# Hats of three taps in two transfers to all 128 partitions, in a four-stage image kernel on one Trainium2 core

## The chip, the cores and the metric

The kernel runs on one core of a Trainium2 chip. The metric is the device time of one execution in microseconds (us), lower is better; runs are compared by their median. The core's engines are TensorE (PE, with its weight loads PEld), VectorE (DVE), ScalarE (ACT), GpSimd (POOL) and SyncE (SP, which here only issues DMA transfers). They run in parallel, each in the order of its own program, and wait for one another at semaphores.

## The reference

Input: 16 images of 64 channels and 16 x 16 pixels, float32. Four stages follow one another; weights and shapes are fixed.

```
x = x + softmax(q k^T / 8) v            # L0: attention between the 64 channels of an image
om = conv3x3(x, w_off)                  # L1: deformable convolution, 9 taps k
py, px = pixel + tap k + offset_k(pixel);  mask = sigmoid(...)
sampled_k = mask * bilinear(x, py, px)  # 0 outside the image
x = relu(batchnorm(sum_k W_k sampled_k))
x = x + Wp softmax(q k^T / 8) v         # L2: attention between the 256 pixels
y = depthwise3x3(norm(x));  o = sum over 4 directions of conv1d_5(y) * sigmoid(G y)
x = x + Wf o;  z = norm(x)              # L3
x = x + W2 (a * sigmoid(g)),  a, g = W1 z
```

## The kernel before

Two images make a pair: 2 x 64 channels fill the 128 partitions, and there are eight pairs, n = 1 to 8. All matmuls are float32. A step of a pair is written as name.n, for example `qk.1`; each engine's program is a written list of such steps (the table `PLAN`, walked by `walk`), and the lists set the order of everything. In the PE list `@m2` or `@p1` names the PSUM bank that a step takes.

The bilinear sampling is made a matrix product. For an offset coordinate p the weight of grid line i is max(0, 1 - |p - i|), a "hat". DVE subtracts the grid (`dist`), ACT takes the absolute value (`abs`), DVE subtracts 1 and clamps at 0 (`hat`) and multiplies the y hats by the mask (`hat_y`). PE transposes the hats (`tr0` to `tr2`, three taps each), ACT copies them out of PSUM and writes them to HBM (`put`, 96 rows of 512 floats: for each tap 16 y rows and 16 x rows, over the 2 x 256 pixels of the pair). SP reads them back spread over partitions (`get0` to `get8`, a tap each): a partition stands for a source pixel (half an image's 256 in two halves), so each needs the row of its y and the row of its x. For a tap, `wt` (128 partitions x 2 x 512 floats) gets the y rows in two transfers of 64 partitions each, and `xe` gets the x rows for partitions 0 to 63 alone, since partitions 64 to 127 need the same ones. ACT copies these to the upper half (`d0` to `d8`, line 712), DVE multiplies (`w0` to `w8`, line 868), and PE multiplies the product by `w_x`, the image already multiplied by the tap's weights (`wx0` to `wx2`), adding up nine taps in one bank `cv` (`s0` to `s8`, line 497). After s8 comes `relu`, and then L2 (`qk2`, `v2`, `logit`, `max`, `exp`, `nrm`, `et`, `av`, `x3`) and L3 (`st1`, `ln1`, `dw`, `y`, `gs`, `gate`, `scan`, `prod`, `fuse`, `x4`, `st2`, `ln2`, `ff`, `u`, `ff2`, `out`, `store`). `ln1` and `ln2` get their scale and shift from five small operations on GpSimd (lines 1009 to 1018).

`xe` and `wt` are a ring of nine slots, a tap each; a get waits until the tap nine before has been sampled, and for the first of three taps until the rows are in HBM.

`warm` and `hot` are filler matmuls of PE on zeros (lines 375 and 381): `WARM` at the start, `HOT` after the last `relu`. The numbers in these tables say how many.

## Time and profile before

| | us |
|---|---|
| median of 3 runs | 281.18 (280.73 to 282.88) |
| the profiled execution, its own time | 282.63 |
| its span, first to last instruction | 280.8 |
| busy: PE / DVE / ACT / POOL | 252.6 / 204.7 / 184.1 / 53.3 |
| weighting on DVE, first to last start | 36.3 to 228.5 |
| mean granted clock of PE | 0.981 |

All rows come from the profiled execution. An engine's busy time is the union of its instructions; "idle before, releaser" is how long the engine sat idle just before an instruction, and whose semaphore ended that. A DMA share of 1.0 means that the 16 DMA engines had a packet in work all the time; GB/s is what these packets moved.

### The profile page before, as it was taken

Reading aid. Unit: us, or ns where it says so; the run is one execution under the profiler, and the core shown is the slowest. Engines: PE = TensorE matmul, PEld = TensorE weight load, DVE = VectorE, ACT = ScalarE, POOL = GpSimd, SP = SyncE. Lnnn points to the kernel's source line nnn. Section 1 sums busy time; section 2 is a strip of 40 time slices with the busy share of each in tenths; the row PEclk is TensorE's granted clock in tenths of the full one; section 3 lists DMA queues with packets and bytes.
Section 4 is the critical chain, followed back from the end, with each engine's and each line's share of the span. In section 5 each row is a group of like instructions: output and inputs, shape, how many; then the busy total and the mean of one; then the engine's idle time right before and its main releaser. Section 6 shows DMA issues by size and latency. Waiting matters only on the chain.

```text
span 280.8 us, 7247 instructions
## 1 busy us (share of the span) xinstructions
PE 252.6 (90%) x2796; PEld 167.5 (60%) x2796; DVE 204.7 (73%) x353; ACT 184.1 (66%) x391; POOL 53.3 (19%) x99
## 2 busy tenths in 40 slices
...
DMA  7505999999999999999999999999999300000000
GB/s 233 204 0 176 242 284 272 322 245 287 280 294 270 240 297 267 241 304 281 258 259 251 248 247 268 268 283 253 244 259 256 110 19 22 2 2 0 9 30 19
DMA packets 22881, 56.47 MB, mean 201 GB/s; under 512 B 4160, under 2 KB 6464, under 8 KB 22720
## 3 DMA queue, kind: packets, MB, share of 16 engines
...
## 4 chain that ended last, share of the span: by engine, by line
PE 51%; DVE 17%; ACT 13%; issue 9%; POOL 8%; ACTq 0%; DVEq 0%; POOLq 0%
PE ps_cv L497 11%; PE ps_quad L579 5%; PE ps_quad L482 5%; PE ps_m L444 5%; DVE sb_wt L868 5%; POOL sb_sc L1012 2%; PE ps_quad L571 2%; PE ps_m L467 2%; PE ps_quad L601 2%; ACT sb_xe L712 2%; PE ps_m L559 2%; DVE sb_b_max L875 2%; PE ps_m L511 2%; ACT sb_gates L774 2%; PE ps_quad L536 2%
## 5 line engine op out<-in xcount | busy, mean ns | idle before, releaser
L868 DVE TENSOR_TENSOR sb_wt<-sb_wt,sb_xe 128x1024 f32<-128x1024 f32 x72 | 87.9, 1233 | 11.7 <-ACT sb_xe L712 11.5
L497 PE MATMUL ps_cv<-sb_wt,sb_w_x 128*64 128x256 f32 x576 | 74.9, 388 | 5.3 <-DVE sb_wt L868 4.4
L497 PEld LDWEIGHTS ps_cv<-sb_wt,sb_w_x 128*64 128x64 f32 x576 | 40.2, 138 | 27.5 <-DVE sb_wt L868 7.9
L712 ACT ACTIVATE sb_xe<-sb_xe 64x512 f32<-64x512 f32 x72 | 44.8, 627 | 3.4 <-ACT sb_hats L686 1.6
L1009 POOL TENSOR_SCALAR sb_sc<-sb_mv 128x1 f32<-128x1 f32 x16 | 9.8, 612 | 116.6 <-DVE sb_mv L940 64.1
L910 DVE SCALAR_TENSOR_TENSOR sb_dw_acc<-sb_z_pad,sb_par,sb_dw_acc 128x256 f32<-128x256 f32 x56 | 23.0, 479 | 6.8 <-ACT sb_dw_acc L762 6.8
L482 PE MATMUL ps_quad<-sb_par,sb_x 64*128 64x256 f32 (+1 forms) x192 | 24.3, 378 | 0.8 <-ACT sb_w_x L703 0.6
L1002 POOL COPY sb_x<-sb_x_pad 128x256 f32<-128x256 f32 x8 | 6.3, 787 | 92.6 <-PE ps_quad L482 57.4
L774 ACT ACTIVATE sb_gates<-ps_quad,sb_gate_bh 128x512 f32<-128x512 f32 x16 | 10.1, 681 | 17.0 <-PE ps_quad L579 17.0
L703 ACT ACTIVATE sb_w_x<-ps_quad 128x1024 f32<-128x1024 f32 (+1 forms) x24 | 19.0, 807 | 3.0 <-PE ps_quad L482 1.8
L482 PEld LDWEIGHTS ps_quad<-sb_par,sb_x 64*128 64x128 f32 x192 | 16.7, 197 | 6.8 <-issue 5.7
L579 PE MATMUL ps_quad<-sb_y_pad,sb_par 32*64 32x256 f32 x640 | 20.4, 383 | 0.3 <-issue 0.3
L847 DVE TENSOR_TENSOR sb_dist<-ps_m,sb_grid 128x1152 f32<-128x1152 f32 x8 | 10.8, 1355 | 11.8 <-PE ps_m L455 11.8
L741 ACT ACTIVATE sb_b_exp<-ps_quad,sb_b_neg 128x256 f32<-128x256 f32 x32 | 14.8, 471 | 5.1 <-DVE sb_b_neg L878 4.8
L381 PE MATMUL ps_cv<-sb_idle 128*64 128x512 f16 x144 | 17.9, 396 | 0.0
L444 PE MATMUL ps_m<-sb_x_pad,sb_par 128*64 128x128 f32 x288 | 17.5, 272 | 0.4 <-DVE sb_x_pad L838 0.4
L579 PEld LDWEIGHTS ps_quad<-sb_y_pad,sb_par 32*64 32x64 f32 x640 | 14.0, 129 | 5.7 <-issue 3.4
L444 PEld LDWEIGHTS ps_m<-sb_x_pad,sb_par 128*64 128x64 f32 x288 | 16.4, 136 | 0.9 <-DVE sb_x_pad L838 0.4
L686 ACT ACTIVATE sb_hats<-ps_m 96x512 f32<-96x512 f32 x24 | 13.6, 590 | 5.2 <-PE ps_m L467 4.4
L467 PE MATMUL ps_m<-sb_par,sb_hat 128*96 128x128 f32 x96 | 13.9, 279 | 1.9 <-ACT sb_hats L686 1.4
L1012 POOL TENSOR_TENSOR sb_sc<-sb_sc,sb_half 128x1 f32<-128x1 f32 x16 | 14.4, 897 | 1.3
L467 PEld LDWEIGHTS ps_m<-sb_par,sb_hat 128*96 128x96 f32 x96 | 9.7, 126 | 7.7 <-issue 6.5
...
## 6 DMA issues: line engine op xcount, KB each, us to landing
sb_wt<-hat_rows SPq DMA_DIRECT2D x144, 256.0 KB, 10.3
sb_xe<-hat_rows SPq DMA_DIRECT2D x72, 128.0 KB, 9.7
hat_rows<-sb_hats ACTq DMA_DIRECT2D x24, 192.0 KB, 7.8
...
sb_x_in<-in_x SPq DMA_DIRECT2D x8, 128.0 KB, 6.0
out_y<-sb_x_in SPq DMA_DIRECT2D x8, 128.0 KB, 1.7
...
sb_par<-in_par SPq DMA_DIRECT2D x1, 192.0 KB, 3.1
```

Of the source, the lines that this page charges most:

```text
L381: nc.tensor.matmul(cv[columns_of(t), :], idle[:, columns_of(t)], idle[:, :], start=True, stop=True)
L444: mm = nc.tensor.matmul(ma[C * h:C * (h + 1), 0:P], par_sb[:, a + 2 * OM * t:a + 2 * OM * (t + 1)], x1_pad[n % 2][:, r:r + HALF_ROWS, t % ...
L467: mm = nc.tensor.transpose(ma[0:ROWS, at:at + P], hat[:, 2 * h + b, axes, :], ident)
L482: mm = nc.tensor.matmul(pair[:, 512 * b + PIX * h:512 * b + PIX * h + k], x1[n % 2][r, 2 * h:2 * (h + 1), :, :], par_sb[r, a:a + k], start ...
L497: mm = nc.tensor.matmul(cv[C * b:C * (b + 1), 0:PIX], w_x[n % 2][:, b, h, k, :], wt[slot(n, k)][:, h, PIX * b:PIX * (b + 1)], start=(k == ...
L579: mm = nc.tensor.matmul(quad[columns_of(d), 512 * i:512 * i + PIX], par_sb[r, a:a + C], rows, start=(j == 0), stop=(j == KS - 1))
L703: nc.scalar.activation(w_x[n % 2][:, :, :, t0:t1, :].rearrange("p b h t c -> p b h (t c)"), held(f"wx{c}", n)[:, :].rearrange("p (b h q) - ...
L712: nc.scalar.activation(xe[i][C:P, :], xe[i][0:C, :], ACT.Copy).then_inc(ev("dup_ok"), 1)
L774: last = nc.scalar.activation(gates[:, s, :, :], of_half(1, s), ACT.Tanh, bias=gate_bh[:, s:s + 1], scale=0.5)
L868: nc.vector.tensor_tensor(wt[i][:, :, :], wt[i][:, :, :], xe[i][:, :].unsqueeze(1).to_broadcast([P, HALVES, 2 * PIX]), ALU.mult)\
L910: nc.vector.scalar_tensor_tensor(out=sum_of, in0=dw_source(t), scalar=col("dw_w", t), in1=sum_of, op0=ALU.mult, op1=ALU.add).then_inc(ev(f ...
L1012: nc.gpsimd.tensor_tensor(scl[:, 1:2], scl[:, 0:1], half[:, :], ALU.pow).then_inc(ev(rstd_ok), 1)
```

## The change

The HBM layout of the hats puts the three taps of a group innermost: 48 y rows (16 lines x 3 taps), then 48 x rows. So the rows of one line for three taps are contiguous, 6 KB. A get is now a group of three taps in two transfers, each to all 128 partitions: `xe` 128 x 3 x 512 and `wt` 128 x 2 x 3 x 512 floats. The ring has four slots of three taps. ACT's copies are gone. The partition order of the source pixels changes with it (runs of eight image rows in place of four), which shows in `x1` and in the reads.

```diff
-RING = 9
+SLOTS = 4
-HOT = {1: 15, 2: 5, 3: 11, 4: 9, 5: 10, 6: 4, 7: 10, 8: 8}
-WARM = {1: 5, 2: 3, 3: 3, 4: 2, 5: 3, 6: 2}
+HOT = {1: 2, 2: 6, 3: 8, 4: 5, 5: 8, 6: 11, 7: 8, 8: 8}
+WARM = {1: 5, 2: 3, 3: 3, 4: 2, 5: 1}
-        hat = sb("hat", [P, 4, AXES, H])
+        hat = sb("hat", [P, 4, GROUPS, 2, H * OF_GROUP])
-        xe = [sb(f"xe{i}", [P, 2 * PIX]) for i in range(RING)]
-        wt = [sb(f"wt{i}", [P, HALVES, 2 * PIX]) for i in range(RING)]
+        xe = [sb(f"xe{i}", [P, OF_GROUP, 2 * PIX]) for i in range(SLOTS)]
+        wt = [sb(f"wt{i}", [P, HALVES, OF_GROUP, 2 * PIX]) for i in range(SLOTS)]
...
-            def get(k):
-                def step(n):
-                    g, t = divmod(k, OF_GROUP)
-                    if t == 0:
-                        sp.wait_ge(rows_out[n % 2][g], 16 * ((n + 1) // 2))
-                    wait_past(sp, ev("smp_mm"), tap(n, k) - RING)
-                    i, a = slot(n, k), 2 * H * t
-                    sp.dma_start(xe[i][0:C, :], rows[n - 1, g, a + H:a + 2 * H, :].unsqueeze(1)
-                                 .to_broadcast([W, RUN, 2 * PIX])).then_inc(slot_x[i], 16)
-                    for j in range(2):
-                        sp.dma_start(wt[i][C * j:C * (j + 1), :, :].rearrange("p h q -> p (h q)"),
-                                     rows[n - 1, g, a + H // 2 * j:a + H // 2 * (j + 1), :].rearrange("(y h) q -> y (h q)", h=HALVES)
-                                     .unsqueeze(0).to_broadcast([W, RUN, HALVES * 2 * PIX])).then_inc(slot_in[i], 16)
+            def get(g):
+                def step(n):
+                    sp.wait_ge(rows_out[n % 2][g], 16 * ((n + 1) // 2))
+                    wait_past(sp, ev("smp_mm"), OF_GROUP * (group(n, g) - SLOTS))
+                    i = slot(n, g)
+                    sp.dma_start(xe[i][:, :, :].rearrange("p t q -> p (t q)"),
+                                 rows[n - 1, g, ROWS // 2:ROWS, :].rearrange("(x t) q -> x (t q)", t=OF_GROUP).unsqueeze(1)
+                                 .to_broadcast([W, HALF_ROWS, OF_GROUP * 2 * PIX])).then_inc(slot_in[i], 16)
+                    sp.dma_start(wt[i][:, :, :, :].rearrange("p h t q -> p (h t q)"),
+                                 rows[n - 1, g, 0:ROWS // 2, :].rearrange("(y k) q -> y (k q)", y=HALF_ROWS).unsqueeze(0)
+                                 .to_broadcast([W, HALF_ROWS, HALVES * OF_GROUP * 2 * PIX])).then_inc(slot_in[i], 16)
                 return step
...
-            def dup(k):
-                def step(n):
-                    i = slot(n, k)
-                    act.wait_ge(slot_x[i], filled(n, k) // 2)
-                    nc.scalar.activation(xe[i][C:P, :], xe[i][0:C, :], ACT.Copy).then_inc(ev("dup_ok"), 1)
-                return step
...
-                    dve.wait_ge(slot_in[i], filled(n, k))
-                    dve.wait_ge(ev("dup_ok"), tap(n, k))
-                    nc.vector.tensor_tensor(wt[i][:, :, :], wt[i][:, :, :],
-                                            xe[i][:, :].unsqueeze(1).to_broadcast([P, HALVES, 2 * PIX]), ALU.mult)\
+                    g, t = divmod(k, OF_GROUP)
+                    i = slot(n, g)
+                    dve.wait_ge(slot_in[i], 2 * filled(n, g))
+                    nc.vector.tensor_tensor(wt[i][:, :, t, :], wt[i][:, :, t, :],
+                                            xe[i][:, t, :].unsqueeze(1).to_broadcast([P, HALVES, 2 * PIX]), ALU.mult)\
...
-                nc.scalar.activation(hat[:, :, :, :].rearrange("p g a i -> p (g a i)"),
-                                     dist[:, :, :, :].rearrange("p g a i -> p (g a i)"), ACT.Abs)\
+                nc.scalar.activation(hat[:, :, :, :, :].rearrange("p j g a (i t) -> p (j g) t (a i)", t=OF_GROUP),
+                                     dist[:, :, :, :].rearrange("p j (g t a) i -> p (j g) t (a i)", t=OF_GROUP, a=2), ACT.Abs)\
...
+            def msk_step(n):
+                pool.wait_ge(ev("tanh_ok"), n)
+                wait_past(pool, ev("hat_y_ok"), n - 1)
+                nc.gpsimd.tensor_scalar(msk1[:, :, :], msk[:, :, :], 1.0, 1.0, ALU.add, ALU.mult).then_inc(ev("msk_ok"), 1)
```

Smaller edits: the mask's + 1 goes from DVE's `hat_y` to GpSimd (`msk`, above), and `hat_y` becomes a plain product; the maximum of L2 comes negated out of the reduction, so its separate negation (line 878) goes, and the scale 1/8 moves into q; the shift of `ln1` and `ln2` takes one operation where it took two, so each norm has four on GpSimd; `nrm`, `prod` and `u` write over one of their inputs in place of a tile of their own.

All five lists are written anew. What bears on the text below is shown at three places. The names are tiles; the digit behind `xe`, `wt` is the slot, `quad` holds the banks p0 and p1.

SP, the first gets. Before:

```order
L324 DMA sb_x_in7<-in_x 128x256
L333 DMA sb_xe0<-hat_rows 64x1x512
L336 DMA sb_wt0<-hat_rows 64x1x1024 x2
L333 DMA sb_xe1<-hat_rows 64x1x512
L336 DMA sb_wt1<-hat_rows 64x1x1024 x2
L333 DMA sb_xe2<-hat_rows 64x1x512
L336 DMA sb_wt2<-hat_rows 64x1x1024 x2
```

and of the change:

```order
L318 DMA sb_x_in7<-in_x 128x256
L325 DMA sb_xe0<-hat_rows 128x1x1536
L328 DMA sb_wt0<-hat_rows 128x1x3072
L325 DMA sb_xe1<-hat_rows 128x1x1536
L328 DMA sb_wt1<-hat_rows 128x1x3072
```

What were nine transfers of 64 partitions for three taps (one L333 and two L336 each) are two of 128.

ACT, where the hats of pair 2 are made. Before, with the copies of `xe`:

```order
L712 ACTIVATE sb_xe0<-sb_xe0 64x512
L693 DMA hat_rows<-sb_hats00 96x512
L693 DMA hat_rows<-sb_hats01 96x512
L686 ACTIVATE sb_hats02<-ps_m0 96x512
L671 ACTIVATE sb_msk<-ps_m1 128x36
L712 ACTIVATE sb_xe1<-sb_xe1 64x512
L693 DMA hat_rows<-sb_hats02 96x512
L678 ACTIVATE sb_hat<-sb_dist 128x1152
L712 ACTIVATE sb_xe2<-sb_xe2 64x512
L649 ACTIVATE sb_at0<-ps_m2 64x128
```

and of the change, from the first pair's hats on:

```order
L678 ACTIVATE sb_hats00<-ps_m1 96x512
L663 ACTIVATE sb_msk<-ps_m2 128x36
L685 DMA hat_rows<-sb_hats00 96x512
L678 ACTIVATE sb_hats01<-ps_m0 96x512
L685 DMA hat_rows<-sb_hats01 96x512
L670 ACTIVATE sb_hat<-sb_dist 128x12x3x32
L678 ACTIVATE sb_hats02<-ps_m2 96x512
L685 DMA hat_rows<-sb_hats02 96x512
L641 ACTIVATE sb_at1<-ps_m1 64x128
L657 ACTIVATE sb_off0<-ps_m0,sb_par 128x128
L650 ACTIVATE sb_mix1<-ps_m0 64x64 x2
```

The copies are gone, and nothing takes their places.

PE, from the last sampling (s8.8) on. Before:

```order
L497 MATMUL ps_cv<-sb_wt8,sb_w_x0 64x256 x4
L547 MATMUL ps_m1<-sb_par,sb_b_nrm1 128x128 x4
L511 MATMUL ps_m2<-sb_x22,sb_par 64x256 x4
L559 MATMUL ps_m1<-sb_e_t10,sb_v21 64x256
L559 MATMUL ps_m1<-sb_e_t11,sb_v21 64x256
L559 MATMUL ps_m1<-sb_e_t10,sb_v21 64x256
L559 MATMUL ps_m1<-sb_e_t11,sb_v21 64x256
L523 MATMUL ps_m0<-sb_pv_w,sb_x22 64x128 x4
L536 MATMUL ps_quad<-sb_k20,sb_q20 128x256 x4
L381 MATMUL ps_cv<-sb_idle 64x512 x30
L547 MATMUL ps_m1<-sb_par,sb_b_nrm0 128x128 x4
L571 MATMUL ps_quad<-sb_y_pad,sb_par 128x256 x4
```

and of the change:

```order
L488 MATMUL ps_cv<-sb_wt3,sb_w_x0 64x256 x8
L580 MATMUL ps_m2<-sb_conv,sb_fuse_h 64x256 x4
L502 MATMUL ps_m0<-sb_x22,sb_par 64x256 x4
L514 MATMUL ps_m2<-sb_pv_w,sb_x22 64x128 x4
L373 MATMUL ps_cv<-sb_idle 64x512 x4
L527 MATMUL ps_quad<-sb_k20,sb_q20 128x256 x4
L373 MATMUL ps_cv<-sb_idle 64x512 x12
L592 MATMUL ps_quad<-sb_z2,sb_par 128x256 x4
L373 MATMUL ps_cv<-sb_idle 64x512 x16
L538 MATMUL ps_m2<-sb_par,sb_b_exp0 128x128 x4
L538 MATMUL ps_m0<-sb_par,sb_b_exp0 128x128 x4
L601 MATMUL ps_m2<-sb_ff_g,sb_ff2_h 64x256 x2
```

The gate and scan of pair 6 (L571, with L579 behind it) stood behind s8.8 and now stand ahead of it, with et1.7 and av.7; ff.5 (L592) and ff2.5 (L601) now stand behind it, and fewer fillers (`sb_idle`).

## Rows read from the trace of the kernel before

**Rows 1.** Page, parts 1 and 2: busy time by engine; DMA's busy tenths in 40 slices.

```profile
PE 252.6 (90%) x2796; PEld 167.5 (60%) x2796; DVE 204.7 (73%) x353; ACT 184.1 (66%) x391; POOL 53.3 (19%) x99
...
DMA  7505999999999999999999999999999300000000
```

**Rows 2.** Windows, three stages: us, each engine's busy us (count), PEclk, DMA share, GB/s.

```profile
0.00:36.30 36.30, 33.16 (x367) 24.10 (x368) 17.46 (x41) 17.93 (x47) 5.70 (x14) 1.00 0.60 173
36.30:230.90 194.60, 176.05 (x1913) 119.25 (x1909) 162.64 (x258) 144.39 (x300) 38.91 (x60) 0.98 0.99 255
230.90:280.80 49.90, 43.34 (x524) 24.18 (x520) 24.59 (x56) 21.77 (x44) 8.68 (x25) 0.96 0.04 12
```

**Rows 3.** Page, part 6: DMA issues; count, KB each, median us to landing.

```profile
sb_wt<-hat_rows SPq DMA_DIRECT2D x144, 256.0 KB, 10.3
sb_xe<-hat_rows SPq DMA_DIRECT2D x72, 128.0 KB, 9.7
hat_rows<-sb_hats ACTq DMA_DIRECT2D x24, 192.0 KB, 7.8
```

**Rows 4.** DMA issues of the window from 44 to 60 us.

```profile
sb_wt<-hat_rows SPq DMA_DIRECT2D x16, 256.0 KB, 14.0
```

**Rows 5.** Windows, as rows 2: input loads; hats with writes; hats alone.

```profile
8.00:10.00 2.00, 1.73 (x26) 1.52 (x26) 1.18 (x3) 0.33 (x2) 0.12 (x1) 1.00 0.94 363
40.00:44.00 4.00, 3.75 (x44) 2.30 (x42) 3.92 (x9) 1.83 (x5) 0.00 (x0) 1.00 1.06 366
200.00:219.00 19.00, 17.43 (x222) 11.75 (x218) 17.05 (x29) 14.22 (x31) 3.82 (x7) 1.00 1.04 254
```

**Rows 6.** Groups by line and form: busy us, mean ns | idle before and its releasers.

```profile
L868 DVE TENSOR_TENSOR sb_wt<-sb_wt,sb_xe 128x1024 f32<-128x1024 f32 x72 | 87.9, 1233 | 11.7 <-ACT sb_xe L712 11.5
...
L712 ACT ACTIVATE sb_xe<-sb_xe 64x512 f32<-64x512 f32 x72 | 44.8, 627 | 3.4 <-ACT sb_hats L686 1.6 <-issue 0.3
...
L381 PE MATMUL ps_cv<-sb_idle 128*64 128x512 f16 x144 | 17.9, 396 | 0.0
...
L375 PE MATMUL ps_cv<-sb_idle 128*64 128x512 f16 x36 | 6.5, 450 | 1.2 <-DVE sb_idle L962 1.2
...
L860 DVE SCALAR_TENSOR_TENSOR sb_hat<-sb_msk,sb_hat 128x576 f32<-128x576 f32 x8 | 6.0, 752 | 0.0
...
L878 DVE TENSOR_SCALAR sb_b_neg<-sb_b_max 128x4 f32<-128x4 f32 x8 | 1.4, 171 | 0.3
```

**Rows 7.** Waits of PE from 36 to 231 us: us in total, times, longest.

```profile
PE ps_cv L497 <- DVE sb_wt L868: 4.4, 6, 1.9
PE ps_m L559 <- ACT sb_e_t L750: 3.6, 3, 2.5
PE ps_quad L536 <- ACT sb_conv L781: 3.0, 2, 1.6
PE ps_m L467 <- ACT sb_hats L686: 1.4, 1, 1.4
```

**Rows 8.** Timeline of SP, the first get: start us, us, what.

```profile
23.67 0.61 SPq L333 DMA_DIRECT2D sb_xe<-hat_rows  x1
```

**Rows 9.** Timeline of PE from 228 us on (first, filler, gs.8 and last rows).

```profile
230.18 1.03 PE L497 MATMUL ps_cv<-sb_wt,sb_w_x 128*64 128x256 f32 x8
...
258.11 3.07 PE L381 MATMUL ps_cv<-sb_idle 128*64 128x512 f16 x18
261.11 1.15 PE L571 MATMUL ps_quad<-sb_y_pad,sb_par 64*128 64x256 f32 x8
...
277.53 0.65 PE L610 MATMUL ps_m<-sb_ff_u,sb_ff_h 128*64 128x256 f32 x4 [0.24 <-DVE sb_ff_u L944]
```

**Rows 10.** Timeline of DVE from 224 us on: depthwise taps and y of pair 8.

```profile
253.95 2.85 DVE L910 SCALAR_TENSOR_TENSOR sb_dw_acc<-sb_z_pad,sb_par,sb_dw_acc 128x256 f32<-128x256 f32 x7
...
257.11 0.41 DVE L918 TENSOR_TENSOR sb_y_pad<-sb_dw_acc 128x256 f32<-128x256 f32 x1
```

**Rows 11.** Timeline of GpSimd (POOL), the last layer norm's first operation.

```profile
271.99 0.19 POOL L1009 TENSOR_SCALAR sb_sc<-sb_mv 128x1 f32<-128x1 f32 x1 [11.73 <-DVE sb_mv L940]
```

More of the change, by code:

```diff
@@ L73 @@
[L73 to L77 removed]
+        warm.1 qk.1@m0 warm.2 attn.1@m0 warm.3 qk.2@m1 at.1@m0 qk.3@m2 mix.1@m1 attn.2@m0 attn.3@m2 x1.1@m1 warm.4
@@ new lines @@
+        s7.4 av.3@m0 s8.4 tr0.7@m1 fuse.2@m2 qk2.4@m1 wx0.6@p0 wx1.6@p1 v2.4@m0 s0.5 s1.5 s2.5 logit.4@p1 wx0.7@p0
+        tr1.7@m1 s3.5 tr2.7@m1 s4.5 s5.5 et0.4@m0 ff.1@p1 et1.4@m0 s6.5 av.4@m0 s7.5 s8.5 ff2.1@m1 wx2.6@p1 qk2.5@m0
+        v2.5@m1 gs.3@p0+p1 tr0.8@m0 s0.6 s1.6 tr2.8@m1 logit.5@p0 wx2.7@p1 fuse.3@m1 s2.6 tr1.8@m0 s3.6 ff.2@p1 wx2.8@p0
+        et1.5@m0 et0.5@m2 wx1.7@p1 ff2.2@m0 av.5@m2 s4.6 wx1.8@p1 s5.6 s6.6 s7.6 s8.6 qk2.6@m2 v2.6@m0 gs.4@p0+p1 s0.7
+        s1.7 s2.7 logit.6@p0 ff.3@p1 fuse.4@m0 wx0.8@p1 ff2.3@m2 s3.7 et0.6@m0 et1.6@m2 gs.5@p0+p1 av.6@m2 s4.7 s5.7
@@ L78 @@
+        s6.7 s7.7 s8.7 fuse.5@m2 v2.7@m0 qk2.7@m1 s0.8 s1.8 logit.7@p0 ff.4@p1 s2.8 s3.8 ff2.4@m0 et0.7@m1 gs.6@p0+p1
+        s4.8 et1.7@m2 s5.8 s6.8 av.7@m2 s7.8 s8.8 fuse.6@m2 qk2.8@m0 v2.8@m2 hot.1 logit.8@p0 hot.2 ff.5@p1 hot.3
+        et0.8@m2 et1.8@m0 ff2.5@m2 av.8@m0 ff.6@p1 hot.4 gs.7@p0+p1 ff2.6@m0 hot.5 gs.8@p0+p1 fuse.7@m0 hot.6 fuse.8@m0
+        ff.7@p0 hot.7 ff2.7@m0 ff.8@p0 hot.8 ff2.8@m0
     """,
     "act": """
-        attn.1 at.1 mix.1 attn.2 attn.3 at.2 halve.1 off.1 wx0.1 prep.1 wx2.1 tanh.1 abs.1 wx1.1 mix.2 at.3 tr0.1 tr1.1
@@ L91 @@
-        wx0.7 wx1.7 v2.5 d4.6 q2.5 ln1.4 k2.5 dw.4 gate.3 d5.6 scan.3 d6.6 tr0.8 d7.6 put0.8 d8.6 ff.2 exp0.5 d0.7
-        exp1.5 d1.7 tr1.8 tr2.8 d2.7 ln2.3 et0.5 et1.5 d3.7 put1.8 put2.8 d4.7 wx1.8 relu.6 wx0.8 ff.3 ln1.5 d5.7 dw.5
-        d6.7 gate.4 d7.7 scan.4 q2.6 k2.6 d8.7 v2.6 wx2.7 d0.8 d1.8 gate.5 d2.8 scan.5 ln2.4 d3.8 relu.7 wx2.8 d4.8
-        exp0.6 exp1.6 q2.7 k2.7 d5.8 et0.6 d6.8 ff.4 et1.6 ln2.5 d7.8 exp0.7 ff.5 d8.8 v2.7 et0.7 exp1.7 ln1.6 dw.6
-        relu.8 et1.7 q2.8 k2.8 v2.8 exp0.8 exp1.8 ln1.7 et0.8 dw.7 gate.6 et1.8 scan.6 gate.7 scan.7 ln1.8 dw.8 ln2.6
```

221 lines of the change are left out of this document (109 added, 112 removed).

## The prediction

> **What bounds the kernel now.** I read the page first, then the same trace in three stages, then the DMA queues, then the waits, then the end of the program.
>
> The page [rows 1]: TensorE (PE) is busy 90% of the span, VectorE (DVE) 73%, ScalarE (ACT) 66%. The DMA line is more telling: 9 in every slice from the fifth to the thirty-first, then almost nothing. So two thirds of the span run with full DMA engines, and PE is nearly full as well.
>
> The stages [rows 2]: 36.3 us until the first weighting (the product of y hats and x hats), 194.6 us until the last sampling matmul, 49.9 us of tail. PE's busy time is 33.16, 176.05 and 43.34 us. In the middle PE idles 194.6 - 176.05 = 18.5 us and the DMA share is 0.99. So in the middle two resources are full at once: PE at 90%, the DMA engines at 99%.
>
> The DMA queues: 144 transfers of 256 KB and 72 of 128 KB carry the hats, 46,080 KB = 47.2 MB, and 24 of 192 KB (4.7 MB) write them out [rows 3]. Every hat transfer goes to 64 partitions. A median one issued between 44 and 60 us lands 14 us after its issue [rows 4], because so much is queued ahead of it. When hats run alone (200 to 219 us) the engines are full (1.04) and move 254 GB/s; the loads at the start, which fill all 128 partitions, move 363 GB/s at a share of only 0.94 [rows 5]. So "full" doesn't mean "at the rate the engines can reach".
>
> The waits: DVE waits 11.5 us for ScalarE's copies of x hats, which in turn wait for transfers [rows 6]. The four longest of PE's waits in the middle are 4.4 us on the weighting and 3.6, 3.0 and 1.4 us, together 8.0, on results of ACT [rows 7].
>
> **The change part by part.**
>
> *Transfers.* A group of three taps now takes 128 x 1536 and 128 x 3072 floats: 128 x 4608 x 4 B = 2.36 MB, where three taps took 3 x 640 KB = 1.97 MB. 24 groups: 56.6 MB, 9.4 MB more. With the 4.7 MB of writes 61.3 MB must pass after the first get at 23.7 us [rows 8]. At the old rate, taken as the 255 GB/s of the middle [rows 2], that is 240 us; at the 363 GB/s of the full-width loads [rows 5] it is 169 us. These are the two ends for the cost I can't see: no row shows a 128-partition hat transfer, nor all engines reading the same rows of HBM at full width. I take the upper rate, because the one thing that separates the 254 from the 363 in the rows, apart from that shared reading, is the width of the destination, and the change mends the width. The packets point the same way: where the writes (which don't land in SBUF) are mixed in, at 40 to 44 us, the sum is 366 GB/s [rows 5], so the engines can do it.
>
> [...]
>
> At 169 us the last hats land near 193 us, long before PE wants them. Transfers cease to bind. They'd bind again below 61.3/(222 - 5 - 23.7) = 317 GB/s, where 222 us is about the new end of sampling (below).
>
> *ScalarE's copies.* 72 x 627 ns, 44.8 us of ACT [rows 6], go. ACT's share in the middle falls from 144.4/194.6 = 74% to about (144.4 - 44.8)/187 = 53%. No copy was itself the bound, the DMA was; but each result that PE waits for on ACT (8.0 of the 18.5 us at least) stood in a queue with nine copies a pair. Abs now writes with a stride; I cost that at nothing, since ACT has 47% of its time free and works a pair ahead there.
>
> *VectorE.* The weighting is the same 128 x 1024 product, 72 x 1233 ns [rows 6]. The separate negation of the maximum goes: 8 x 0.17 = 1.4 us. hat_y stays near its 752 ns; below it could be 600, above 1200, 8 times, beside work for a later pair. The depthwise taps no longer alternate between the two accumulators. Seven alternating ones take 2.85 us [rows 10]; one after another on one accumulator each can't start before the last has ended, 7 x 0.48 (the 2.85 us less six overlaps) = 3.4 us and a little, so 0.5 us a pair, 4 us in all, at most 1 us a pair. DVE ends near 204.7 - 1.4 + 4 = 207 us, of which 207 - 24.6 (its tail, [rows 2]) = 182 lie before the last sampling: 82% of 223 us. It reached 17.05 of 19 us, 90%, before [rows 5]. It doesn't bind.
>
> *GpSimd.* Eight mask additions appear (0.19 us for a column by the nearest row [rows 11]; I allow up to three times that), beside the clamp of the hats on DVE, whose neighbour hat_y takes 752 ns, which covers them; if not, 0.6 us per pair on a chain that runs a pair ahead. Both layer norms lose one of five small operations: alone 0.19 us [rows 11] and a gap of 0.08, twice in pair 8's chain, 0.5 us.
>
> *PE.* The matmuls are the same. Before the end of sampling PE had 33.16 + 176.05 = 209.2 us, of which 6.5 fillers [rows 2, 6], so 202.7 of work. Behind it 43.34 - 17.9 (the hot fillers) = 25.4 us of work follow. In the new order gs.6, et1.7 and av.7 stand before the last sampling and ff.5, ff2.5 behind it. gs takes 3.5 us (261.11 to the end of the scans near 264.6, [rows 9]); the other two and the two that take their place about cancel (four transposes and four matmuls of 64 x 256 against four of 128 x 256 and two of 64 x 256). So 3.5 us move ahead: 202.7 + 3.5 + 14/18 x 6.5 = 211.3 us before the end of sampling.
>
> *PE's idle time.* 3.1 us in the first stage stay. Of the 18.5 in the middle I take half, 9 us: the 4.4 us on the weighting should go and some of the 8.0 on ACT, but the order is fixed and each wait that goes uncovers another. The bounds are 0 and 18.5. Sampling ends at 211.3 + 3.1 + 9 = 223 us, against 231.2 [rows 9].
>
> *The tail.* Before: 280.8 - 231.2 = 49.6 us, and the rows show why it is not shorter: gs.6 and gs.7 stand before pair 8's attention and convolution, and gs.8 starts at 261.1 us though its input was ready at 257.5 [rows 10], behind 3.07 us of fillers [rows 9]. In the new order I follow pair 8 with the durations of the old tail (the 38 PE, 46 DVE and 49 ACT rows of its timeline, of which [rows 9 to 11] are some). Microseconds from the end of sampling: relu, fuse.6, qk2 2.4; q, k, logit, maximum 5.8; exp 7.9 (behind ln2.5 of ACT); normalised 9.8; transposed, copied, av 12.3; x3, statistics, GpSimd's 1.4 us 15.0; ln1, depthwise, y 20.0; gs 24.1; gate, scan, product 27.9; fuse, statistics, ln2 32.1; ff to u 35.4; ff2, out, store 38.7. With 1.3 us of slips: 40 us, 9.6 less. A third of that is order alone.
>
> **Sum.** 223 + 40 = 263 us of span. The profiled run gave 282.63 us beside its span of 280.8, the median of the runs is 281.18; so median and span differ by 0.4 us, and I say 264 us.
>
> **Rivals.**
>
> *Waits move, little is won in the middle.* All 18.5 us of PE's idle time come back: 211.3 + 3.1 + 18.5 = 233, and the tail slips by 2 more: 275 us. For it: every engine walks a fixed order, and DVE's share rises. Against it: DMA and ACT, which ended or fed most waits, have room. Its upper end is no change, 280 us.
>
> *Nearly gapless PE.* Idle 2 us in the middle: 216 + 39 = 255.5 us. For it: PE was busy 17.43 of 19 us even under the old bound [rows 5]. Against it: DVE would need 182 of 216 us from the very start, 84%, and 90% once weighting has begun.
>
> *The DMA engines stay the bound, now with more bytes: slower.* What holds the hats at 254 GB/s is not the width but that all 16 engines read the same few rows of HBM at a time, which the new transfers still do. Then 61.3/0.255 = 240 us, the last group lands at 264, three weightings and samplings and the tail follow: 264 + 5 + 40 = 309 us. The point from which it decides: at 289 GB/s the last group lands at 236 us and the kernel takes its old 281; below that it is slower. The place to see it is the DMA line, 9 throughout to slice 34. For it: nothing in the rows shows a shared read at full rate. Against it: 366 GB/s with the writes mixed in [rows 5] shows neither the engines nor HBM as a whole at their end at 254.
>
> *The ring doesn't do what it says:* four slots of three taps free only when all three are sampled, so a slot's refill comes later than with nine single ones. At 2.36 MB/363 GB/s = 6.5 us per group and three groups ahead that is covered; at 254 GB/s it merges with the rival above.
>
> **How the numbers follow.** Forecast 264 (its own range 257 to 270) 0.55; waits move 0.24, of it 0.04 in no change; nearly gapless 0.10; DMA bound 0.11. Faster by over 1%, about what a measurement of this kernel can tell from no change: 0.55 + 0.20 + 0.10 = 0.85; within 1% 0.04; slower 0.11. The range 254 to 280 leaves out the DMA case and little else.
>
> **What would show it.** Right: DMA rates over 330 GB/s while hats run, DMA digits below 9 or gaps between groups, hats landing well under 14 us after issue, no DVE wait on transfers, sampling ended near 223 us, a tail near 40 us, ACT near 140 us busy. Wrong: a DMA line of 9 with 250 to 290 GB/s and DVE waiting for sb_wt; or PE idle still near 18 us before the end of sampling; or a tail over 45 us. If DVE's products run longer than 1233 ns beside the denser transfers, the middle falls with it.

## The result

The kernel after takes 318.66 us, median of 4 runs (311.79 to 325.23); the kernel before took 281.06 us beside it (4 runs, 280.73 to 282.88). The ratio is 1.113, 95% interval 1.1011 to 1.1249: 11% slower, where 264 us was forecast. This ratio counts of the kernel after only the two executions within 1.5% of its fastest (311.79 and 314.67 us), which is why it lies below 318.66/281.06. The profiled execution below is the longest of the four, 325.23 us at a span of 323.2.

**The page of the kernel after**, parts 1 and 2: busy time by engine, DMA's busy tenths in 40 slices (here 8.1 us each) and what they moved. It answers to [rows 1].

```profile
PE 266.5 (82%) x2756; PEld 169.6 (52%) x2756; DVE 206.6 (64%) x345; ACT 143.1 (44%) x320; POOL 42.3 (13%) x95
...
DMA  7409999999999999999999999999999999100000
GB/s 230 150 26 226 254 224 268 279 283 268 274 281 235 237 218 229 273 253 220 226 236 241 251 232 238 256 282 230 230 236 242 257 229 226 42 1 18 18 2 32
```

PE and DVE have fallen to 82% and 64% of the span: no engine is the bound. The DMA line is 9 until slice 34, at 218 to 283 GB/s: the picture that the prediction gave for its rival with the DMA bound, and not the 330 GB/s of the forecast.

**The same three stages** as [rows 2] (to the first weighting, to the last sampling, tail):

```profile
0.00:45.80 45.80, 39.43 (x398) 27.54 (x400) 20.13 (x47) 21.72 (x55) 8.65 (x22) 0.93 0.69 181
45.80:283.30 237.50, 192.49 (x1966) 123.15 (x1964) 164.84 (x252) 101.61 (x225) 24.34 (x49) 0.91 0.98 240
283.30:323.20 39.90, 34.58 (x402) 18.93 (x398) 21.66 (x49) 19.75 (x40) 9.29 (x24) 0.99 0.05 15
```

The middle grew from 194.6 to 237.5 us and moves 240 GB/s. The first weighting starts 9.5 us later, but no wait for a transfer is shown before it. About half of the delay is the new order: VectorE's list now has `dist` and `hat` of pair 3 ahead of it, and with fast transfers (run 1 below) or half the bytes (run 8) it still starts about 4.5 us later than before, at 40.8 to 40.9 us. In the rest of the delay PE stood still for 2.16 us without a wait that the profile shows ("issue"), and then had a granted clock of 0.65 from 36.3 to 45 us, where run 1 has 1.00:

```profile
35.93 2.29 PE L473 MATMUL ps_quad<-sb_par,sb_x 64*128 64x64 f32 x10 [2.16 <-issue]
```

The tail is 10.0 us shorter. PE's granted clock is 0.91 in the middle (0.98 before), where it now idles between samplings.

**Waits** of DVE and PE for the whole span, and the **transfers** of part 6, which answer to [rows 7] and [rows 3]:

```profile
DVE sb_wt L855 <- DMA sb_wt<-hat_rows: 50.0, 18, 4.4
```

```profile
PE ps_cv L488 <- DVE sb_wt L855: 30.2, 16, 5.2
```

```profile
sb_wt<-hat_rows SPq DMA_DIRECT2D x24, 1536.0 KB, 32.7
sb_xe<-hat_rows SPq DMA_DIRECT2D x24, 768.0 KB, 25.7
hat_rows<-sb_hats ACTq DMA_DIRECT2D x24, 192.0 KB, 13.1
```

DVE waited on no transfer before (its 11.5 us were for ScalarE's copies, [rows 6]); now it waits 50 us for wt, and PE waits 30 us for its products, where it had waited 4.4 ([rows 7]). **Groups** by line, answering to [rows 6]:

```profile
L855 DVE TENSOR_TENSOR sb_wt<-sb_wt,sb_xe 128x1024 f32<-128x1024 f32 x72 | 84.8, 1219 | 50.1 <-DMA sb_wt<-hat_rows 50.0
...
L896 DVE SCALAR_TENSOR_TENSOR sb_dw_acc<-sb_z_pad,sb_par,sb_dw_acc 128x256 f32<-128x256 f32 x56 | 25.7, 482 | 5.9 <-ACT sb_dw_acc L751 3.5
...
L670 ACT ACTIVATE sb_hat<-sb_dist 128x1152 f32<-128x1152 f32 x8 | 14.4, 1794 | 4.4 <-PE ps_m L458 2.8
```

Two groups of the kernel before that were not shown, the depthwise taps and Abs:

```profile
L910 DVE SCALAR_TENSOR_TENSOR sb_dw_acc<-sb_z_pad,sb_par,sb_dw_acc 128x256 f32<-128x256 f32 x56 | 23.0, 479 | 6.8 <-ACT sb_dw_acc L762 6.8
```

```profile
L678 ACT ACTIVATE sb_hat<-sb_dist 128x1152 f32<-128x1152 f32 x8 | 9.3, 1160 | 0.0
```

Two questions follow. Why does a transfer to 128 partitions pass at 240 GB/s? And what would the kernel take if it passed faster?

### The profile page after: what moved, and what is told of

It reads as the page before. It is cut to its first block, busy times and chain, and to the rows that moved or that the text cites. A ratio compares the mean times of both kernels' runs of the same rounds, so it can differ in the third digit from the quotient of the medians.

```text
span 323.2 us, 6876 instructions
## 1 busy us (share of the span) xinstructions
PE 266.5 (82%) x2756; PEld 169.6 (52%) x2756; DVE 206.6 (64%) x345; ACT 143.1 (44%) x320; POOL 42.3 (13%) x95
## 2 busy tenths in 40 slices
DMA packets 12511, 65.88 MB, mean 204 GB/s; under 512 B 1472, under 2 KB 3776, under 8 KB 9280
## 3 DMA queue, kind: packets, MB, share of 16 engines
q1 hardware_dynamic: 9792, 60.73, 75.9%
## 4 chain that ended last, share of the span: by engine, by line
DMA 54%; PE 26%; DVE 7%; issue 4%; ACT 3%; POOL 3%; SPq 1%; ACTq 0%; DVEq 0%; POOLq 0%
DMA sb_wt<-hat_rows 50%; PE ps_cv L488 6%; DMA hat_rows<-sb_hats 5%; DVE sb_wt L855 3%; PE ps_quad L570 3%; PE ps_m L436 3%; PE ps_quad L473 2%; PE ps_quad L562 2%; PE ps_quad L592 1%; PE ps_m L382 1%; PE ps_m L458 1%; PE ps_m L601 1%; PE ps_m L538 1%; PE ps_cv L367 1%; POOL sb_sc L1017 1%
## 5 line engine op out<-in xcount | busy, mean ns | idle before, releaser
L855 DVE TENSOR_TENSOR sb_wt<-sb_wt,sb_xe 128x1024 f32<-128x1024 f32 x72 | 84.8, 1219 | 50.1 <-DMA sb_wt<-hat_rows 50.0
L488 PE MATMUL ps_cv<-sb_wt,sb_w_x 128*64 128x256 f32 x576 | 82.8, 424 | 33.2 <-DVE sb_wt L855 30.2
L488 PEld LDWEIGHTS ps_cv<-sb_wt,sb_w_x 128*64 128x64 f32 x576 | 42.7, 150 | 63.4 <-DVE sb_wt L855 32.1
L896 DVE SCALAR_TENSOR_TENSOR sb_dw_acc<-sb_z_pad,sb_par,sb_dw_acc 128x256 f32<-128x256 f32 x56 | 25.7, 482 | 5.9 <-ACT sb_dw_acc L751 3.5
L1008 POOL TENSOR_SCALAR sb_sc<-sb_mv 128x1 f32<-128x1 f32 x16 | 3.9, 246 | 152.4 <-DVE sb_mv L890 96.9
L570 PEld LDWEIGHTS ps_quad<-sb_y_pad,sb_par 32*64 32x64 f32 x640 | 13.8, 129 | 8.2 <-issue 6.0
L458 PE MATMUL ps_m<-sb_par,sb_hat 128*96 128x128 f32 x96 | 16.4, 305 | 0.6 <-DVE sb_hat L847 0.5
L670 ACT ACTIVATE sb_hat<-sb_dist 128x1152 f32<-128x1152 f32 x8 | 14.4, 1794 | 4.4 <-PE ps_m L458 2.8
L737 ACT ACTIVATE sb_e_t<-ps_m 128x512 f32<-128x512 f32 x16 | 9.3, 599 | 11.4 <-PE ps_m L538 11.3
L781 ACT ACTIVATE sb_ff_a<-ps_quad,sb_par 128x512 f32<-128x512 f32 x8 | 5.5, 689 | 19.1 <-PE ps_quad L592 19.1
L373 PE MATMUL ps_cv<-sb_idle 128*64 128x512 f16 x112 | 13.6, 381 | 0.0
## 6 DMA issues: line engine op xcount, KB each, us to landing
sb_xe<-hat_rows SPq DMA_DIRECT2D x24, 768.0 KB, 25.7
```

The costliest lines, as they stand in the source:

```text
L373: nc.tensor.matmul(cv[columns_of(t), :], idle[:, columns_of(t)], idle[:, :], start=True, stop=True)
L458: mm = nc.tensor.transpose(ma[0:ROWS, at:at + P], hat[:, 2 * h + b, g, :, :], ident)
L488: mm = nc.tensor.matmul(cv[C * b:C * (b + 1), 0:PIX], w_x[n % 2][:, b, h, k, :], wt[slot(n, k // OF_GROUP)][:, h, k % OF_GROUP, PIX * b:PI ...
L570: mm = nc.tensor.matmul(quad[columns_of(d), 512 * i:512 * i + PIX], par_sb[r, a:a + C], rows, start=(j == 0), stop=(j == KS - 1))
L670: nc.scalar.activation(hat[:, :, :, :, :].rearrange("p j g a (i t) -> p (j g) t (a i)", t=OF_GROUP), dist[:, :, :, :].rearrange("p j (g t ...
L855: nc.vector.tensor_tensor(wt[i][:, :, t, :], wt[i][:, :, t, :], xe[i][:, t, :].unsqueeze(1).to_broadcast([P, HALVES, 2 * PIX]), ALU.mult) ...
```

## Experiments: why the hats pass at 240 GB/s

All change only the source or form of the two transfers in `get` (run 3 also the layout in HBM and the writes); where the source is `in_par`, the hats are left out of the computation, and the work and order of every engine stay. Times of one execution each; the kernel before gave 278.9 to 281.5 us beside them (medians). The kernel after itself spread over 311.8 to 325.2 us, so single times of 318 to 326 us aren't told apart.

**1. Own lines.**

```
-    rows[...].unsqueeze(1).to_broadcast([W, HALF_ROWS, OF_GROUP * 2 * PIX])       # xe
+    par[:, 0:OF_GROUP * 2 * PIX]
-    rows[...].unsqueeze(0).to_broadcast([W, HALF_ROWS, HALVES * OF_GROUP * 2 * PIX])   # wt
+    par[:, 0:HALVES * OF_GROUP * 2 * PIX]
```

> The kernel after, where both hat transfers of every group read 128 lines of the input in_par, one own line for each partition, in place of the few lines of hat_rows that several partitions share (same bytes, same destination, same issues and waits; the hats are left out of the computation). Theory A, shared lines: it is reading the same few HBM lines for many partitions that holds the hats at 240 GB/s. Then these transfers pass 350 GB/s or more, the DMA digits in the middle fall under 9, VectorE's waits for sb_wt (50.0 us) fall under 15, and the time is near the forecast, 262 to 270 us. Theory B, the port or the side of SBUF and the computing engines cap the rate: it stays at 235 to 255 GB/s and the time at 310 to 325 us.

Measured: 282.42 us. Its page (DMA and GB/s) and its transfers:

```profile
DMA  7506997999991853799979897759680900000001
GB/s 232 205 0 191 421 419 261 417 427 419 394 429 84 334 195 151 263 321 413 367 275 309 297 374 280 238 210 403 242 338 15 358 9 21 0 4 21 21 0 37
...
sb_wt<-in_par SPq DMA_DIRECT2D x24, 1536.0 KB, 9.6
sb_xe<-in_par SPq DMA_DIRECT2D x24, 768.0 KB, 6.0
```

The same bytes to the same partitions pass at 394 to 429 GB/s when they run, and DVE never waits for them. So theory B falls. But the time is 282 us and not the 262 to 270 expected: a second error, taken up below.

**2. The same sharing from other lines, and 3. hat_rows' lines 68 KB apart.**

```
+    par[0:W, 0:...].unsqueeze(1).to_broadcast([W, HALF_ROWS, ...])           # 2, xe
+    par[0:HALF_ROWS, 0:...].unsqueeze(0).to_broadcast([W, HALF_ROWS, ...])   # 2, wt
-    hat_rows (PAIRS, GROUPS, ROWS, 2 * PIX)
+    hat_rows (PAIRS, GROUPS, HALF_ROWS + W, 17408)                           # 3
```

> The same shape of reading as the kernel after (16 lines of 6 KB, each for 8 partitions, and 8 lines of 12 KB, each for 16), but from in_par, whose lines lie further apart than those of hat_rows; the hats are left out. Theory A: shared reading alone is enough, so 240 GB/s and 310 to 325 us. Theory A2, what counts is that hat_rows' lines lie in one run of 96 KB: over 300 GB/s and under 285 us. Theory B: 240 GB/s too.

> The kernel after with the lines of hat_rows set 68 KB apart, in place of 6 KB and 12 KB end to end (the put goes in two transfers). Theory A2 (the small run of addresses): over 300 GB/s, the time under 285 us. Theory A (shared lines whatever their place) and theory B: 240 GB/s and 310 to 325 us.

Measured: 318.52 and 325.5 us, with DMA digits of 9 to slice 33 and 34. Where the lines lie doesn't matter; theory A2 falls.

**5 and 6. Only wt, or only xe, from own lines** (one line each of the diff of 1).

> The kernel after with own lines of in_par for wt's transfers only (two thirds of the hats' bytes); xe's still read 16 shared lines, and there every one of the 16 DMA engines reads a line of its own eight times over, if the engines take the partitions in blocks of eight. The y hats are left out. If sharing slows a transfer wherever it is (wt 38 MB at 420 GB/s, xe 19 MB at 245): 90 + 77 + 19 for the writes = 186 us, DMA doesn't bind, 282 to 286 us. If only sharing between engines costs (wt), xe passes fast too, with under 10 us from issue to landing.

> The kernel after with own lines of in_par for xe's transfers only; wt's 8 shared lines of 12 KB are read for 16 partitions each. The x hats are left out. If sharing slows a transfer wherever it is: 38 MB at 245 GB/s + 19 at 420 + writes 19 us = 219 us, about where the order itself ends, 283 to 295 us. If only wt's kind of sharing costs, xe gives nothing back and it is the same.

Measured: 300.9 us with wt from own lines (315 to 346 GB/s in slices 5 to 9, then 222 to 312, at DMA digits of 9), 325.69 us with xe from own lines. The first lies outside both expectations (xe landed after 18.7 us, not under 10), the second is as slow as with both transfers in the slow form. That form isn't slow for its own bytes alone: where wt has it, xe's fast transfers beside it give nothing back (219 us of transfers had been worked out, which would have hidden). A half-mended pair of transfers is worth nothing or half.

**9. Own lines, in two halves of 64 partitions; 7. the kernel before with own lines.**

```
+    for j in (0, C):
+        sp.dma_start(xe[i][j:j + C, ...], par[j:j + C, 0:OF_GROUP * 2 * PIX])    # 9, and so for wt
+    sp.dma_start(xe[i][0:C, :], par[0:C, 0:2 * PIX])                             # 7, and so for wt
```

> The kernel with own lines of in_par for all hat transfers (as the first experiment, 6 and 12 KB a line, 282.4 us), but each transfer split in two of 64 partitions, lower half and upper half, one after the other on the same queue. Theory P, the 64 partitions hold it: the rate falls from the 394 to 429 GB/s of the first experiment to 250 to 300 GB/s, the DMA digits go to 9 and the time over 295 us. If the length of the lines (2 and 4 KB before) was what held the kernel before at 250, and not the 64 partitions, it stays at 282 to 284 us.

> The kernel before, with all hat transfers from own lines of in_par to the same 64 partitions (hats left out). Theory P, the width of the destination holds a transfer to 64 partitions at about 250 GB/s: the middle stays at a DMA share of 0.99, 250 to 260 GB/s, and the time at 278 to 283 us. Theory A, only the shared reading did: the rate rises over 330 GB/s while hats run, the DMA digits fall under 9, and the time falls to 268 to 276 us, because the engines then wait less.

Measured: 318.45 us and 280.06 us, the DMA digits 9 nearly throughout, at 207 to 287 and 229 to 322 GB/s. So the prediction's reading of width was right as far as it went: transfers to 64 partitions pass near 250 GB/s, from shared lines and from own ones. Mending the width uncovered a second cause at nearly the same rate.

**10, 14 and 13. How many lines, and in what form.** 32 lines for 4 partitions each (10), 16 for 8 (14), and for wt alone 8 for 16 partitions in a row with xe from own lines (13).

```
+    par[0:P // k, 0:...].unsqueeze(1).to_broadcast([P // k, k, ...])    # k = 4, 8, 16
```

> [...] If the cost of sharing grows with the number of readers: 300 to 380 GB/s, and 282 to 290 us. If any repeated line is enough: 240 to 260 GB/s and 315 to 326 us.

> [...] 32 lines for 4 partitions each gave 280.6 us and 400 GB/s and more; 16 lines for xe alone 300.9 us. If the number of different lines decides, with its threshold between 32 and 16: 300 to 320 us. If only the 8 lines of wt do: 282 to 290 us.

> [...] If it is the small number of different lines (8) that costs: 320 to 326 us again. [...]

Measured: 280.64 us (373 to 428 GB/s in most full slices), 323.11 and 372.31 us. The second is just above its nearer range, the last far above its 320 to 326. The last one's page, beside 9792 packets on this queue in every other variant of the new kernel with 48 hat transfers:

```profile
DMA  8147786756765777766766776676645753100000
...
q1 hardware_dynamic: 9600, 60.73, 51.9%
```

The engines are busy 5 to 8 tenths in most slices, though DVE waits 100 us for them, and 192 packets are missing, 8 for each of the 24 transfers of wt (9792 - 9600 = 24 x 8), all of them under 512 B: 1280 such packets here, 1472 in the kernel after. Run 9, with twice the transfers and the same bytes, has 10,560 packets, 768 more, again all under 512 B (2240): 16 for each of its 48 more transfers, as many as there are engines. So a transfer whose source has an outer count of 8 has 8 such closing packets where the others have 16. The windows agree: from 100 to 104 us, with wt's packets and the hats' writes in work and none of xe's, the DMA share is 0.53, at 221 GB/s. By both, 8 of the 16 engines work on it (my reading; no row names an engine). So the split over the engines follows how the source is written, and in every run so far "few lines" and "outer count 16" had changed together. Two runs part them.

**17. 128 different lines with outer count 16, and 18. one line with outer count 128.**

```
+    par[:, 0:...].rearrange("(b a) q -> a b q", b=HALF_ROWS)   # 17: partition 8a+b reads line 16b+a
+    par[0:1, 0:...].to_broadcast([P, ...])                     # 18
```

> Both hat transfers read 128 own lines of in_par, no line twice, but the source is written as 16 blocks of 8 partitions (partition 8a+b reads line 16b+a), the form that the transfers of the kernel after have. Theory A, repeated lines cost: nothing is repeated, so 400 GB/s and 280 to 284 us, as in the first experiment. [...]

> Both hat transfers read one single line of in_par for all 128 partitions (outer count 128, the most repeated reading that there can be). Theory A, repeated lines cost: at most the 240 GB/s of 8 and 16 lines, 315 us or more. Theory D, the outer count of 16 costs and repetition is free: 400 GB/s, 280 to 284 us.

Measured: 319.88 us, and 281.91 us. Page and transfers of 17:

```profile
DMA  7309999999999999999999999999999999100000
GB/s 261 125 29 222 242 226 277 280 279 267 280 286 232 233 227 240 271 260 222 236 233 256 252 244 248 247 278 251 241 245 257 251 244 238 38 1 19 19 2 33
...
sb_wt<-in_par SPq DMA_DIRECT2D x24, 1536.0 KB, 32.1
```

and of 18:

```profile
DMA  7606997999993781889989995869380900000001
GB/s 207 231 0 211 396 420 262 389 431 417 425 430 146 285 289 49 338 315 414 365 287 301 346 378 194 285 243 400 136 336 19 348 16 21 0 4 21 21 0 37
...
sb_wt<-in_par SPq DMA_DIRECT2D x24, 1536.0 KB, 9.8
```

Run 17 repeats no line and is as slow as the kernel after, to the slice; run 18 reads one line 128 times and is as fast as own lines. Theory A, which had been mine since experiment 1, is dead: repeated reading costs nothing here. The form costs. With an outer count of 128 or 32 the transfers pass at 373 to 431 GB/s in most full slices, with 16 (blocks of 8 adjacent partitions) at about 240.

Why is not shown. With an outer count of 16 all engines have packets in work, unlike with 8, and still move less: from 60 to 220 us run 17 has a DMA share of 1.02 at 253 GB/s, run 18 one of 0.77 at 294. No row shows which engine wrote which partition, or what made its packets take longer.

## Experiments: what the kernel takes when transfers don't bind

Runs 4 and 8 are one execution each, 11 and 12 medians of ten, 15 and 16 medians of four.

**4. A third of the groups.**

```
+    if g > 0 and group(n, g) > SLOTS:
+        sp.dma_start(xe[i][:, 0, 0:PIX], ...)      # 128 x 1 KB, and the same for wt
+        return
```

> The kernel after in which only the first of the three groups of a pair is transferred (and the first four groups whole), the others are 2 transfers of 128 x 1 KB: the work and order of every engine stays, the transfers are down to about 0.4 of the bytes (hats of those groups are left out). If the order, and not the transfers, were what makes the kernel late, it stays over 290 us. If the transfers are all that is wrong with the forecast, it gives what the forecast said for an order without a bound by transfers: 258 to 270 us, PE's granted clock 0.95 or more in the middle, and VectorE's waits for DMA under 10 us.

Measured: 290.77 us, DVE waiting 2.7 us for wt in all and 13.8 us for the positions (`dist`). That is the first expectation, by 0.8 us: with 0.4 of the bytes the kernel is still late, and the forecast of 258 to 270 us for such an order was wrong. Of the 8 us above run 1, 3.7 are there at the first weighting already (44.6 us against 40.9), while the first four groups pass whole in the slow form.

**8. Float16 hats, computation complete.**

```
+    hats, xe, ye and hat_rows in F16; wt = [sb(f"wt{i}", [P, HALVES, 2 * PIX]) for i in range(9)]
-    wait_past(sp, ev("smp_mm"), OF_GROUP * (group(n, g) - SLOTS))
+    wait_past(sp, ev("wt_ok"), OF_GROUP * (group(n, g) - SLOTS))
-    nc.vector.tensor_tensor(wt[i][:, :, t, :], wt[i][:, :, t, :], xe...)
+    nc.vector.tensor_tensor(wt[(tap(n, k) - 1) % 9][:, :, :], ye[i][:, :, t, :], xe...)
```

> The kernel after with the hats in float16 from ScalarE's copy on (hats, hat_rows, xe, and a new ye for the y hats), the product written in float32 to a ring of nine taps; nothing is left out. It halves the bytes, 28.3 MB of hats and 2.4 of writes. At 245 GB/s or a little less, as lines are 3 and 6 KB, they take 125 to 150 us: DMA doesn't bind, and the time is that of the order, as with own lines: 279 to 286 us. If the product with float16 inputs takes longer than 1219 ns, the middle grows by up to 72 times that.

Measured: 282.04 us, as with own lines. The weighting's group shows no idle time before it. The three stages, to be read against the prediction's sum:

```profile
L858 DVE TENSOR_TENSOR sb_wt<-sb_ye,sb_xe 128x1024 f32<-128x1024 f16 x72 | 84.6, 1217 | 0.0
```

```profile
0.00:40.90 40.90, 36.84 (x402) 25.88 (x404) 19.62 (x47) 21.79 (x55) 8.64 (x22) 1.00 0.59 174
40.90:239.90 199.00, 179.47 (x1958) 119.10 (x1956) 163.79 (x253) 101.06 (x225) 34.96 (x49) 0.97 0.52 138
239.90:280.20 40.30, 34.99 (x406) 19.20 (x402) 21.50 (x48) 19.75 (x40) 9.29 (x24) 1.00 0.05 15
```

Sampling ends near 240 us where the sum said 223. PE is busy 216.3 us before it (211.3 forecast) and idle 4.1 + 19.5 = 23.6 us (3.1 + 9 forecast); the tail is 40.3 (40). One place shows how. Waits of DVE, samplings on PE, and windows of the same stretch:

```profile
DVE sb_dist L836 <- PE ps_m L449: 10.7, 4, 6.2
```

```profile
85.11 5.39 PE L490 MATMUL ps_cv<-sb_wt,sb_w_x 128*64 128x256 f32 x24 [2.52 <-DVE sb_wt L858]
...
97.51 2.76 PE L490 MATMUL ps_cv<-sb_wt,sb_w_x 128*64 128x256 f32 x24
```

```profile
76.90:85.10 8.20, 4.19 (x54) 2.76 (x50) 6.46 (x18) 3.72 (x15) 1.08 (x3) 0.91 0.36 101
85.10:90.30 5.20, 5.19 (x26) 2.91 (x28) 5.16 (x8) 0.00 (x0) 0.00 (x0) 0.50 0.28 83
```

In the order, the short attention steps of pairs 6 to 8 stand together here, and PE and the other engines wait for each other in turn. PE is busy 4.19 of 8.2 us, its clock then falls to 0.50, 24 samplings take 5.39 us in place of 2.76, and DVE waits 6.2 us for a product of the positions that stands behind them.

**11. The same with that place reordered.**

```
-  (PE)  s5.2 attn.7@m2 ... x1.7@m2 s6.2 s7.2 s8.2 off.6@m0 qk2.2@m1 gs.1@p0+p1 v2.2@m0 off_t.6@m1
+  (PE)  s5.2 s6.2 s7.2 s8.2 attn.7@m2 ... x1.7@m2 off.6@m0 qk2.2@m1 off_t.6@m1 gs.1@p0+p1 v2.2@m0
-  (DVE) w5.2 x3.1 st1.1 ... dw7.1 y.1 w6.2 w7.2 w8.2 x1.6
+  (DVE) w5.2 w6.2 w7.2 w8.2 x3.1 st1.1 ... dw7.1 y.1 x1.6
```

> The float16 kernel (282.0 us, DMA unbound) with four places of the order changed: the weightings and samplings 6 to 8 of pair 2 stand before the attention of pairs 6 to 8 in VectorE's and TensorE's order, and off_t.6 stands before the scans of pair 1 on TensorE. In the float16 kernel TensorE idles at 77 to 85 us, these samplings run at half clock (5.39 us for 24), and VectorE waits 6.2 us at 92 to 98 us for off_t.6. If the order is what is left of the miss: 3 to 8 us less, 274 to 279 us. If the waits only move: 281 to 283 us.

Measured: 282.56 us, 1.0005 of before (0.9954 to 1.0057). These samplings run at the full clock again (40 in 4.52 us), and nothing is won. Windows, and DVE's waits from 60 to 110 us:

```profile
76.90:85.10 8.20, 6.94 (x82) 5.45 (x78) 5.81 (x17) 3.14 (x13) 1.28 (x4) 1.00 1.01 250
85.10:90.30 5.20, 3.09 (x26) 2.41 (x28) 5.02 (x11) 2.87 (x7) 0.00 (x0) 0.77 0.31 78
```

```profile
DVE sb_conv L913 <- ACT sb_conv L770: 5.0, 1, 5.0
DVE sb_dist L836 <- PE ps_m L449: 2.5, 1, 2.5
```

PE's idle stretch comes a few us later, and in place of 6.2 us for the positions DVE waits 2.5 for them and 5.0 for the scan of pair 1, which they had been put ahead of. Waits moved, as the second expectation had it.

**12. The kernel before with float16 hats**, in its own order, with its 64-partition transfers and ScalarE's copies (the edit of 8, in nine slots for `xe` and `ye`).

> The kernel before with the hats in float16 from ScalarE's copy on, in its own order and with its transfers to 64 partitions and ScalarE's copies; nothing is left out. The bytes of the hats halve to 23.6 MB, DMA no longer binds. If the DMA bound cost the kernel before its waits on ScalarE's copies (11.5 us of VectorE) and some of TensorE's 18.5: 268 to 276 us. If its order is as tight as its engines: 278 to 281 us.

Measured: 279.96 us, ratio 1.0 (0.9955 to 1.0046). Its DMA line:

```profile
DMA  7503667546563453343531435445552000000000
```

Mostly 3 to 6 where 9 had stood, and no time is won. The weighting's group (before: 11.7 us of idle time, 11.5 of it for ScalarE's copies, [rows 6]) and the middle, to be read against [rows 2]:

```profile
L870 DVE TENSOR_TENSOR sb_wt<-sb_ye,sb_xe 128x1024 f32<-128x1024 f16 x72 | 87.8, 1232 | 11.3 <-issue 4.1
```

```profile
36.40:230.60 194.20, 175.73 (x1915) 119.24 (x1911) 162.69 (x258) 144.66 (x302) 40.04 (x60) 0.98 0.44 127
```

The waits put down to copies fall from 11.5 to 3.7 us, but DVE idles as long as before, now without a wait that the profile shows ("issue", 4.1) and for PE to free a slot of the ring (3.4), and PE's idle time in the middle is 194.20 - 175.73 = 18.5 us, what it was. The DMA engines of the kernel before, at a share of 0.99, bound nothing. This is the more useful of the two lessons: the forecast had counted on what their release would give.

**15 and 16. Also the product and w_x in float16**, on the new order and on the old.

```
-  wt = [sb(f"wt{i}", [P, HALVES, 2 * PIX]) ...]      w_x = [sb(..., [P, 2, HALVES, TAPS, C]) ...]
+  wt = [sb(f"wt{i}", [P, HALVES, 2 * PIX], F16) ...] w_x = [sb(..., [P, 2, HALVES, TAPS, C], F16) ...]
```

> The float16 kernel on the order of the kernel after (282.0 us), and also the product wt and the weights w_x in float16, so that the 576 sampling matmuls are float16; nothing is left out. Four float16 fillers of 512 columns take 0.43 us in the profile, eight float32 samplings of 256 columns 1.0 to 1.1 us: 72 x 0.6 = 43 us of TensorE's time go. If TensorE's work bounds this kernel (251 of 280 us busy): 240 to 262 us. If the chains between engines and the order do: 268 to 280 us. Faster than the kernel before in both cases.

> The same (hats, product and w_x in float16) on the order of the kernel before (280.0 us with float16 hats alone), with ScalarE's copies and the transfers to 64 partitions. If TensorE's work bounds: 240 to 262 us. If this order, with its later attention of the last pair and its longer tail (49.6 us against 39.9), gains less from it than the new one: some 5 us above the run on the new order.

Measured: 264.74 us (0.9432 of before, 0.9355 to 0.9509) and 261.81 us (0.9357, 0.9307 to 0.9406). The first lies between its two ranges, the second in its lower one. Both beat both kernels. The page and the groups of the run on the old order:

```profile
PE 212.3 (82%) x2508; PEld 143.3 (55%) x2508; DVE 166.8 (64%) x353; ACT 183.5 (71%) x391; POOL 40.3 (16%) x99
...
L870 DVE TENSOR_TENSOR sb_wt<-sb_ye,sb_xe 128x1024 f16<-128x1024 f16 x72 | 48.8, 688 | 18.3 <-ACT sb_xe L713 10.8
...
L498 PE MATMUL ps_cv<-sb_wt,sb_w_x 128*64 128x256 f16 x288 | 28.0, 287 | 5.2 <-DVE sb_wt L870 4.1
```

PE loses 38 us of work and DVE 38 against run 12 (250.3 and 204.7 us busy), and 19 us of span come of it: half. PE idles 47 us of 260. So the engines' work counts in part and the chains between them for the rest; how the 19 us divide between PE and DVE no run shows. That the old order would gain less was wrong; it is 3 us ahead, although its tail is still 49.0 us (the last sampling ends at 210.65): its sampling is done 13 us earlier than the new order's (223.82).

## Why the prediction was wrong, and where it was right

- **Transfers: the step that failed.** It took 363 GB/s because "the one thing that separates the 254 from the 363 in the rows, apart from that shared reading, is the width of the destination". The width did hold the rate before (runs 7 and 9), but the input loads of [rows 5] differ from the hats in one thing more, how the source is written, and the new form passes at 240 GB/s. The 366 GB/s with the writes mixed in said nothing of it. The rival with the DMA bound named the lower end, the DMA line and a time of 309 us at a chance of 0.11; 318.7 came. With the rate measured its sum holds: 24 + 61.3/0.240 = 279 us for the last group, and the last weighting starts at 280.1. Its reason (the same few rows of HBM) was wrong as well: run 18, one line for all partitions, takes 281.91 us.
- **The break-even of 289 GB/s** is contradicted by no run: at 240 slower, at about 400 level. But level is not the gain that the forecast saw above it.
- **PE's idle time: the second failure, hidden by the first.** The sum gave 223 us to the end of sampling by halving PE's 18.5 us of waits. Without a transfer bound it was 239.9: 5.0 us more of PE work, of which 2.6 are samplings at half clock (5.39 less 2.76), and 11.5 us more idle time. The rest of the 5.0 stays open. "Waits move" (275 us, at its upper end 280) is what would have come with fast transfers: 282.4, 280.6 and 281.9 us, its upper end or just above. The halving rested on a wait that the rows don't show: "ScalarE's copies of x hats, which in turn wait for transfers". In [rows 6] ScalarE idles 3.4 us before its copies, 1.6 of it for its own hats, and no transfer is named. Run 12 answers the step: transfers no longer full, PE idle for the same 18.5 us.
- **The tail: right, step by step.** 39.9 us (40 forecast) and 40.3 in run 8, where pair 8's y ends 19.9 us and its gs 23.8 us after sampling (20.0 and 24.1 forecast). But part of it was only moved ahead of the end of sampling, where PE has 216.3 us of work against 209.2 (2.1 more had been forecast).
- **ScalarE:** 143.1 us busy, 41 less (44.8 less expected). "A stride at nothing" was wrong in size: Abs takes 1794 ns against 1160 before, 8 times 0.63 = 5 us, hidden as ScalarE has room. The copies' 45 us brought no time either, in this order; no run takes them out of the old order, or gives the new order to the old transfers, so a gain of one that the other eats up is not ruled out. Runs 15 and 16, where the old order is 3 us ahead, point that way.
- **VectorE:** 206.6 us (207 forecast; 204.9 in run 8); the depthwise taps 25.7 us, 2.7 more than before, where 4 had been allowed (pair 8's seven take 3.23 us, 2.85 before, 3.4 worked out). hat_y (756 ns) and GpSimd's mask (506 ns) as expected.
